# Routing weights sent with the rows, two-by-two addition, and four shared groups ahead of the experts instead of three

## The edit

The exponent of each chosen logit less the largest is now taken block by block and put behind each row, as four more words (264 become 268); the result of an expert is multiplied by that number when it is copied out of PSUM. Behind the experts the four results of a row are added two and two, in place, and one last instruction for each tile multiplies the sum by the reciprocal of the sum of the four and adds it to the row. The division of the weights ahead of the early groups is gone. Four shared groups run ahead of the experts, one among them, and three behind; `TURNS` says after which part of which group how many pairs of tiles are added up (its entries sum to 16), and each group's results are now added ahead of its last turn. The list of semaphore names is left out here.

```diff
-ROW = D + 2 * TOP
+ROW = D + 3 * TOP
...
     FB = FS // P
-    EARLY = 3
+    EARLY = 4
...
     YR = 4
+    PICK_STEPS = 4
+    WEIGHTS = 4
...
         gate_den = sb("gate_den", [P, tiles])
-        top_val = sb("top_val", [P, tiles, 8])
+        top_val = [sb(f"top_val{n}", [P, 2, 8]) for n in range(2)]
...
         meant = sb("meant", [P, 4, TOP])
-        meant_no = sb("meant_no", [P, 4, TOP])
-        back_to = sb("back_to", [P, 4])
+        meant_words = sb("meant_words", [P, 4, 2, TOP])
+        back_to = sb("back_to", [P, WEIGHTS, 4, 2])
...
         DVE_CONSTS = 2
-        MARK = {"diffs": 1, "padded": 8, "from": 31, "gate_den": 35}
+        MARK = {"padded": 7, "from": 30, "sums": 31, "gate": 34}
...
-        TURNS = ((0, 1, 0, 3), (1, 1, 0, 3), (1, 1, 0, 2), (1, 1, 1, 0))
+        TURNS = ((0, 0, 0, 3, 0), (1, 1, 1, 3, 0), (1, 1, 1, 2, 2))
...
             for i in range(tiles // 2):
-                wait(sp, "pick_step", 2 * TOP * (i - YR + 1))
+                wait(sp, "pick_step", PICK_STEPS * (i - YR + 1))
...
                     .then_inc(picked_in[i % YR], 16)
-            sp.wait_ge(S["pick_step"], TOP * tiles)
             for t in range(tiles - GT, tiles):
+                sp.wait_ge(S["pick_step"], PICK_STEPS * (t // 2 + 1))
...
                 wait(pool, "hn_ready", b + 1)
-                pool.tensor_copy(rows[:, b % RING, :, D + TOP:ROW], place_no[:, 2 * b:2 * b + 2, :]) \
+                pool.tensor_copy(rows[:, b % RING, :, D + TOP:D + 2 * TOP], place_no[:, 2 * b:2 * b + 2, :]) \
...
                 wait(pool, "named_ready", 2 * b + 2)
+                wait(pool, "weights_ready", b + 1)
...
-            for n in range(-1, blocks + 2):
+            def weights(b):
+                wait(act, "hn_ready", b + 1)
+                wait(act, "top_diff_ready", b + 1)
+                act.activation(rows[:, b % RING, :, D + 2 * TOP:ROW], top_diff[:, 2 * b:2 * b + 2, :],
+                               ACT.Exp).then_inc(S["weights_ready"], 1)
+            for n in range(-1, blocks + 3):
...
                         .then_inc(S["qt_ready"], 1)
-                if n >= blocks - 1:
+                if there(n - 3):
+                    weights(n - 3)
+                if blocks - 1 <= n < blocks + 2:
...
-            act.wait_ge(S["route_dve"], MARK["diffs"])
+            wait(act, "top_diff_ready", blocks)
...
             def store(g):
-                act.wait_ge(S["pick_step"], TOP * GT * (g + 1))
+                act.wait_ge(S["pick_step"], PICK_STEPS * (GT // 2) * (g + 1))
...
                     if f == FB - 2:
-                        while stored < min(g, weighed_by(g - 1, FB - 1) // 2):
+                        while stored < min(g, weighed_by(g - 1, FB) // 2):
...
                     wait(dve, "named_ready", 2 * (b - 1))
+                    dve.tensor_tensor(top_diff[:, 2 * b:2 * b + 2, :], top_val[b % 2][:, :, 0:TOP],
+                                      top_val[b % 2][:, :, 0:1].broadcast_to([P, 2, TOP]),
+                                      ALU.subtract).then_inc(S["top_diff_ready"], 1)
                     for j in range(2):
-                        last = dve.max_index(top_idx[b % 2][:, j, :], top_val[:, 2 * b + j, :],
+                        last = dve.max_index(top_idx[b % 2][:, j, :], top_val[b % 2][:, j, :],
...
                     for j in range(2):
-                        last = dve.max(top_val[:, 2 * b + j, :], logits[:, 2 * b + j, 0:EXPERTS])
+                        last = dve.max(top_val[b % 2][:, j, :], logits[:, 2 * b + j, 0:EXPERTS])
...
-            made_by(dve.tensor_tensor(top_diff[:, :, :], top_val[:, :, 0:TOP],
-                                      top_val[:, :, 0:1].broadcast_to([P, tiles, TOP]), ALU.subtract),
-                    "diffs")
...
             dve.wait_ge(S["route_act"], 2)
-            made_by(dve.tensor_reduce(top_sum[:, :], combine[:, :, :], AXIS.X, ALU.add))
+            made_by(dve.tensor_reduce(top_sum[:, :], combine[:, :, :], AXIS.X, ALU.add), "sums")
             n = made_by(dve.tensor_scalar(gate_den[:, :], gate_den[:, :], 1.0, None, ALU.add))
+            after(MARK["sums"])
+            made_by(dve.reciprocal(top_sum[:, :], top_sum[:, :]))
             after(n)
-            n = made_by(dve.reciprocal(shared_gate[:, :], gate_den[:, :]))
-            made_by(dve.reciprocal(top_sum[:, :], top_sum[:, :]), "gate_den")
-            after(made[0])
-            made_by(dve.tensor_tensor(combine[:, :, :], combine[:, :, :],
-                                      top_sum[:, :].unsqueeze(2).broadcast_to([P, tiles, TOP]),
-                                      ALU.mult))
+            made_by(dve.reciprocal(shared_gate[:, :], gate_den[:, :]), "gate")
+            after(MARK["gate"])
...
                 wait(dve, "down_psum", pair + 1)
-                dve.tensor_copy(down_e[u].rearrange("p s d -> p (s d)"), down_banks[pair % 2][:, :]) \
+                wait(dve, "back_to_ready", pair // 2 + 1)
+                weight = back_to[:, pair // 2 % WEIGHTS, 2 * (pair % 2):2 * (pair % 2) + 2, 1:2]
+                dve.tensor_tensor(down_e[u], down_banks[pair % 2][:, :].rearrange("p (s d) -> p s d", s=2),
+                                  weight.broadcast_to([P, 2, D]), ALU.mult) \
...
                 if step == 0:
                     for v in range(2):
                         dve.wait_ge(tile_in[u + v], 16 * tile_loads(2 * half + v))
-                    wait(dve, "meant_no_ready", half)
+                    wait(dve, "meant_words_ready", half)
                     dve.tensor_tensor(meant[:, :, :], meta[:, :, 0:TOP],
                                       tile_owner[:, first:first + 4].unsqueeze(2)
                                       .broadcast_to([P, 4, TOP]), ALU.is_equal) \
                         .then_inc(S["meant_ready"], 1)
                 if step == 1:
                     wait(dve, "meant_ready", half + 1)
-                    wait(dve, "back_ready", half)
-                    dve.tensor_tensor(meant_no[:, :, :], meant[:, :, :], meta[:, :, TOP:2 * TOP],
-                                      ALU.mult).then_inc(S["meant_no_ready"], 1)
+                    wait(dve, "back_to_ready", half)
+                    dve.tensor_tensor(meant_words[:, :, :, :],
+                                      meant[:, :, :].unsqueeze(2).broadcast_to([P, 4, 2, TOP]),
+                                      meta[:, :, TOP:3 * TOP].rearrange("p t (w k) -> p t w k", w=2),
+                                      ALU.mult).then_inc(S["meant_words_ready"], 1)
                 if step == 2:
-                    wait(dve, "meant_no_ready", half + 1)
-                    dve.tensor_reduce(back_to[:, :], meant_no[:, :, :], AXIS.X, ALU.add) \
-                        .then_inc(S["back_to_ready"], 1)
+                    wait(dve, "meant_words_ready", half + 1)
+                    wait(dve, "down_ready", 2 * (half - WEIGHTS + 1))
+                    dve.tensor_reduce(back_to[:, half % WEIGHTS, :, :], meant_words[:, :, :, :], AXIS.X,
+                                      ALU.add).then_inc(S["back_to_ready"], 1)
                 if step == 3:
                     wait(dve, "back_to_ready", half + 1)
-                    dve.tensor_tensor(back[:, first:first + 4], back_to[:, :],
+                    dve.tensor_tensor(back[:, first:first + 4], back_to[:, half % WEIGHTS, :, 0],
                                       slot_no[:, first:first + 4], ALU.max) \
                         .then_inc(S["back_ready"], 1)
...
-            def weigh(i, g):
-                wait(dve, "shared_added", GT * g)
+            def weigh(i):
+                rows_of = picked[i % YR]
+                done = PICK_STEPS * i
                 dve.wait_ge(picked_in[i % YR], 16 * (i // YR + 1))
-                for k in range(TOP):
-                    for j in range(2):
-                        t = 2 * i + j
-                        tile = tile_of(t)
-                        if k > 0:
-                            wait(dve, "pick_step", 2 * TOP * i + 2 * (k - 1) + j + 1)
-                        dve.scalar_tensor_tensor(tile, picked[i % YR][:, j, k, :],
-                                                 combine[:, t, k:k + 1], tile, ALU.mult, ALU.add) \
-                            .then_inc(S["pick_step"], 1)
+                dve.tensor_tensor(rows_of[:, :, 0:2, :], rows_of[:, :, 0:2, :], rows_of[:, :, 2:4, :],
+                                  ALU.add).then_inc(S["pick_step"], 1)
+                wait(dve, "pick_step", done + 1)
+                dve.tensor_tensor(rows_of[:, :, 0, :], rows_of[:, :, 0, :], rows_of[:, :, 1, :],
+                                  ALU.add).then_inc(S["pick_step"], 1)
+                wait(dve, "pick_step", done + 2)
+                for j in range(2):
+                    t = 2 * i + j
+                    tile = tile_of(t)
+                    dve.scalar_tensor_tensor(tile, rows_of[:, j, 0, :], top_sum[:, t:t + 1], tile,
```

(20 more changed lines are left out.)

## The computation

```python
x = x + xattn(layernorm(x), ctx, ...)         # 64 sequences x 64 rows x 256
h = layernorm(x)
logits = h @ router_weight.T                  # 32 experts
topv, topi = top_k(softmax(logits), 4)
topv = topv / sum(topv)                       # so only exp(logit - largest) matters
act = silu(h @ w_gate[e]) * (h @ w_up[e])     # 96 wide, e = each of the four
out = sum over the four of topv * (act @ w_down[e])
shared = (silu(h @ sw_gate) * (h @ sw_up)) @ sw_down   # 512 wide
x = x + out + sigmoid(h @ sgate_w) * shared
```

## The kernel as it stood

| | before |
|---|---|
| device time, median of three | 583.53 us |
| profiled execution, its own time | 583.61 us |
| its span in the trace | 581.8 us |
| PE busy | 564.4 us (97%) |
| DVE busy | 353.5 us (61%) |
| ACT busy | 249.0 us (43%) |
| POOL busy | 315.2 us (54%) |
| DMA, mean over the span | 179 GB/s |

### Its profile

How to read it: one execution, slowest core, us unless ns; L and a number is a source line. 1 busy time by engine, 2 the same in 40 slices (tenths; PEclk the granted TensorE clock), 3 DMA queues, 4 the chain that set the end, 5 groups by cost and what they waited for, 6 DMA issues and landing times.

```text
span 581.8 us, 13182 instructions
## 1 busy us (share of the span) xinstructions
PE 564.4 (97%) x3980; PEld 444.3 (76%) x3980; DVE 353.5 (61%) x1153; ACT 249.0 (43%) x627; POOL 315.2 (54%) x531
## 2 busy tenths in 40 slices
PE   8999999999999898999999999999999999989997
PEld 7999999999997563658777778777888886546554
DVE  4557677767775646413454655555555555299994
ACT  4655544544564222014555556565555652000110
POOL 3113888888888888840365655555566557300000
PEclk9999999999999989999999999999999999999999
DMA  6884765565544682233455555546555542598933
GB/s 201 276 268 137 245 223 180 166 219 181 166 143 153 165 231 102 85 102 105 140 176 166 156 153 165 165 148 173 159 175 159 160 129 100 200 371 323 332 145 128
DMA packets 65907, 104.35 MB, mean 179 GB/s; under 512 B 9808, under 2 KB 52816, under 8 KB 65744
## 3 DMA queue, kind: packets, MB, share of 16 engines
q1 hardware_dynamic: 48112, 63.62, 36.5%
q0 software_dynamic: 12672, 35.14, 16.5%
q10 hardware_dynamic: 5056, 4.75, 2.5%
HBM read 59.84 MB, written 43.65 MB: 178 GB/s over the span
## 4 chain that ended last, share of the span: by engine, by line
PE 61%; POOL 18%; issue 9%; DVE 5%; DMA 3%; SPq 2%; ACT 1%; POOLq 0%; ACTq 0%; DVEq 0%
PE bank L669 13%; POOL sent L433 12%; PE bank L883 11%; PE bank L910 9%; PE bank L691 7%; PE bank L855 5%; PE bank L879 4%; DVE resid L1397 3%; PE bank L893 3%; PE bank L907 2%; PE bank L662 2%; SPq L330 2%; DMA resid<-x 1%; POOL h_rstd L405 1%; PE bank L921 1%
## 5 line engine op out<-in xcount | busy, mean ns | idle before, releaser
L475 POOL DMA_INDIRECT returned<-arena,back x136 | 132.5, 974 | 113.1 <-DVE back L1323 65.6
L433 POOL DMA_INDIRECT sent<-rows,slot x128 | 128.5, 1004 | 23.5 <-issue 18.5
L669 PE MATMUL bank<-hnt,ws_gu 128*128 128x512 f32 x256 | 117.8, 609 | 1.2 <-DVE slot_prod L1097 1.0
L669 PEld LDWEIGHTS bank<-hnt,ws_gu 128*128 128x128 f32 x256 | 49.1, 194 | 56.2 <-issue 52.0
L883 PE MATMUL bank<-w_gu,arena 128*128 x416 | 79.0, 327 | 0.4 <-ACT arena L565 0.4
L883 PEld LDWEIGHTS bank<-w_gu,arena 128*128 128x128 f32 x416 | 66.0, 190 | 0.6 <-issue 0.6
L565 ACT COPY arena<-bank 128x512 f32<-128x512 f32 x68 | 39.4, 581 | 62.1 <-PE bank L855 62.1
L1279 DVE TENSOR_TENSOR arena<-bank,arena 128x192 f32<-128x192 f32 x68 | 24.2, 356 | 67.9 <-ACT arena L571 67.8
L494 ACT ACTIVATE act_t<-bank 128x512 f32<-128x512 f32 x28 | 16.7, 597 | 111.0 <-PE bank L669 111.0
L1397 DVE SCALAR_TENSOR_TENSOR resid<-arena,combine,resid 128x256 f32<-128x256 f32 x128 | 51.6, 482 | 8.2 <-DMA arena<-returned 8.2
L593 ACT COPY hnt<-w_gu 128x384 f32 x128 | 56.0, 512 | 0.0
(11 more groups left out here) (178 smaller groups left out, 953.8 us busy)
## 6 DMA issues: line engine op xcount, KB each, us to landing
arena<-returned SPq DMA_DIRECT2D x16, 1024.0 KB, 6.5
rows<-sent SPq DMA_DIRECT2D x104, 132.0 KB, 2.2
w_gu<-w_gate_up SPq DMA_DIRECT2D x16, 384.0 KB, 4.8
sent<-rows SPq DMA_DIRECT2D x1, 4224.0 KB, 15.8
rows<-sent SPq DMA_DIRECT2D x128, 33.0 KB
resid<-x SPq DMA_DIRECT2D x16, 256.0 KB, 5.1
att_plain<-ctx_t SPq DMA_DIRECT2D x16, 256.0 KB
att_plain<-ctx SPq DMA_DIRECT2D x16, 256.0 KB, 3.0
```

The costliest lines, as they stand in the source:

```text
L433: pool.indirect_dma_start(out=sent, out_offset=bass.IndirectOffsetOnAxis(ap=slot[:, 2 * b + j, k:k + 1], axis=0), in_=rows[:, u, j, :], in ...
L475: pool.indirect_dma_start(out=returned, out_offset=bass.IndirectOffsetOnAxis(ap=back[:, t:t + 1], axis=0), in_=down_e[u][:, s, :], in_offs ...
L669: last = pe.matmul(bank[:, :], ws_gu[:, c, at:at + P], hnt[:, c, 512 * g:512 * g + 512], start=(c == 0), stop=(c == DC - 1))
```

## Forecast, written ahead of the run

It took TensorE to bound the kernel ahead of the experts and VectorE behind them: 507.3 + 69 - 4.4 - 2.7 + 21 = 590 us, with 2.5 and 2 us more about 594; it expected 593 us, 585 to 600, slower.

## On the chip

New time over old: 1.0105, so slower.

The changed kernel takes 589.44 us, the median of ten executions (588.03 to 590.51), against 583.16 us for ten of the kernel before: a ratio of 1.0105, 95% interval 1.0087 to 1.0122, so some 6.3 us slower. The profiled execution took 590.84 us, its span is 589.1 us.

The account below looks back on a forecast made before the run.

Parts of the forecast that it names:

- the forecast mechanism: Behind the experts: VectorE's unchanged amount of summing begins a group later, with nothing behind it to hide it; 593 us expected.
- the sum came to 594: Whole kernel: VectorE through at 590 us, plus 2.5 us for the last store and 2 us from span to device time.
- Ahead of the experts TensorE alone sets the pace, so a fourth group costs 20.65 us.: Ahead of the experts: little idle time on TensorE, a group costs 13.73 + 6.92 = 20.65 us, experts start some 21 us later.
- Behind them VectorE is the bound and starts 21 us later.: Behind the experts: VectorE, which began its sums at 507.34 us before, starts 21 us later and is through at 590 us.
- A sum for 256 rows takes 3.05 us.: Sums behind the experts: four dependent steps, 1.2 + 0.7 + 0.4 + 0.5 us and 0.25 of waits, against 3.2 us.
- VectorE has 69 - 4.4 - 2.7 us to do from its first sum on.: Behind the experts: 69 us of VectorE work, less 4.4 us for one group fewer and 2.7 us for cheaper sums.
- Weights in the rows cost 1 or 2 us at most, as table switches.: Near the end of attention: exponentials add some activation table switches, 1 or 2 us at most; PSUM copy keeps its size.
- The strongest way to the other side, 581 us if a sum ran in clearly under 2.5 us.: Behind the experts: sums clearly under 2.5 us for 256 rows make TensorE the bound again, its stall gone; about 581 us.

## Afterwards

### Why the prediction was right

The change is slower, as forecast, and the forecast mechanism is in the trace: VectorE sets the end. But that mechanism is only about half of the loss. It was forecast at about 11 us (the sum came to 594, against 583) and cost 3.5; a loss in attention that was put at next to nothing cost 3.8. That the sum of the two came near is luck: without attention's 3.8 us the changed kernel would have taken about 585.6 us (589.4 less 3.8, an estimate), 2.5 us more than before.

**Main cause of the measured 6.3 us: two losses of like size. The weights in the rows make attention 3.8 us longer. And a shared group moved ahead of the experts costs its full 20.6 us there and gets back only 17.1 us behind them (86.8 to 69.7), because VectorE, not TensorE, then sets the end: 3.5 us.** These 7.3 us are the difference of the two profiled executions; the medians, 589.44 and 583.16, differ by 6.3. The runs that separate the two:

- The group moved alone, with the old weights and sums, made the kernel 8.8 us slower (592.79 against 583.99). The stretch behind the experts then gave back 11.4 us (75.4 us long); the two-by-two sums shorten it by another 5.7.
- Weights and sums alone, with three groups ahead, cost 5.0 us (588.96 against 583.99); in the profiled execution attention alone was 5.4 us longer, and with the group moved alone 0.6. The sums bring next to nothing while TensorE has four groups behind the experts (87.5 us there, against 86.8 before; 1.7 us of the 87.5 are a lower granted clock). So on top of weights and sums the group adds 1.3 us by the medians, which is not clear of noise.

Point by point:

- *Ahead of the experts TensorE alone sets the pace, so a fourth group costs 20.65 us.* Right: the experts' loads could start at 261.25 us, TensorE came to them at 289.3. From the end of attention to the experts it took 20.6 us more.
- *Behind them VectorE is the bound and starts 21 us later.* Right as to the bound: the chain stays on VectorE from its first sum, and TensorE was through at 577.8 us, VectorE at 586.4. With one of the two additions left out, 20 us less work for it, the stretch fell only from 69.7 to 66.8 us; so VectorE is the bound, by 2.9 us. The start was mis-sized: its first sum starts at 531.68 us against 507.34, 24.3 us later, since attention's 3.8 us come on top of the group.
- *A sum for 256 rows takes 3.05 us.* Mis-sized: 2.78. The lengths were right (1.22 + 0.69 + 0.88 with two overlapping), but the waits between dependent steps were put at 0.25 us together, and each costs 0.03 or 0.04. Over 16 sums that is 4.3 us.
- *VectorE has 69 - 4.4 - 2.7 us to do from its first sum on.* Mis-sized too: the 69 us counted all products of the stretch, but four of the twelve that are left now run before the first sum, while it waits for its load, 2.8 us. With a start 3.3 us later, sums 4.3 us shorter and these 2.8, the end of VectorE comes out at 590.2 + 3.3 - 4.3 - 2.8 = 586.4 us, as measured.
- *Weights in the rows cost 1 or 2 us at most, as table switches.* This step failed, in size and in mechanism. Attention became 3.8 us longer, all of it before the table switches. Of this, 1.9 us (146.9 to 148.8 us from the third block's copy to the last's) is the exponential's place in ScalarE's order, 0.21 us in front of a copy that TensorE waits for, in each block: with it three copies later most blocks were 11.35 to 11.4 us apart again instead of 11.57, though the total (588.95 us) didn't show it. Another 1.55 us is the second block, 11.6 us long before and 13.15 after; four unused words in the rows of the kernel before cost 1.9 us by themselves (585.78 against 583.85) and lengthened the same block to 12.95. The last 0.4 us lies ahead of that block and is not explained.
- *The strongest way to the other side, 581 us if a sum ran in clearly under 2.5 us.* It would not have been reached. With one addition less, so with sums far under 2.5 us, the kernel took 587.09 us: two sums are left for after TensorE's last group, and attention's loss stays. Nor did TensorE's wait of 2.6 us go where four groups stay behind: with the cheaper sums it was 2.2.

The Trainium skill, "ScalarE: Activation LUTs", section "What ACT_TABLE_LOAD costs", puts a switch to another table set at about 1.28 us for the load and 1.38 us more for a drain. The trace agrees with the first figure and shows nothing of the second. ScalarE near the end of attention in the changed kernel (timeline, start us, length us):

```profile
195.75 0.21 ACT L509 ACTIVATE rows<-top_diff 128x8 f32<-128x8 f32 x1
195.98 1.28 ACT L498 ACT_TABLE_LOAD   x1
197.27 0.60 ACT L498 ACTIVATE act_t<-bank 128x512 f32<-128x512 f32 x1
```

The load begins 0.02 us after the instruction ahead of it ends, and the next begins 0.01 us after the load. One load stands at 186.29 us and two in each of the three blocks behind it, and the delay against the kernel before doesn't grow over them: the shared products beside them start at 182.96, 192.63, 202.08 and 209.70 us, against 179.14, 188.80, 198.25 and 205.84, 3.8 to 3.9 us late each time.

### What to carry to other kernels

Moving work from one side of a stage to the other gains only where the engine that does it has idle time on the new side. Where it is busy there, the move costs the full length of the work (20.6 us here), and at best the old side gives that back. Here it gave back 17.1 us with the cheaper sums and 11.4 with the old ones, since a second engine was close behind: in the kernel before, VectorE waited only 5.2 us for TensorE ahead of its last additions. Price both engines for the stretch that is left, counting from when each can start, and count only the work that can't run before that. And a cheap instruction put into every block goes where its engine waits anyway, not ahead of a copy that the bounding engine needs: 0.21 us in each block came to 1.9 us of attention there, though moving it did not show in the time of the whole. And where a forecast comes near, compare it stage by stage: here one term was 7.5 us too large and another 3.8 too small.

### What the runs showed of the hardware

- VectorE's instructions that wait for the one directly ahead start 0.03 to 0.04 us after it has ended (532.90 to 532.93 us), while those that wait only for the one two places ahead start before the last has ended: eight of 0.48 us each take 3.25 us, so they start 0.4 us apart. Splitting a chain into four dependent, wider steps lost less than expected: 2.78 us against 3.2 for eight narrow ones over the same words. The Trainium skill, "VectorE: DVE Perf Modes", section "The DRAIN you can't avoid", says that a semaphore after each operation costs nothing over one after the last. No run here takes the semaphores away. What the trace shows is that a semaphore after each narrow one doesn't keep them from overlapping, and that a wait for the instruction directly ahead does.
- Granted clock in the early shared groups (a share of 2.4 GHz; a mean below 1.00 is a stretch partly at 1.2 GHz). The last products of the first group have a mean of 0.72 before and 0.55 after, those of the second 0.80 and 1.00; the eight matmuls of that first stretch took 5.40 and 6.72 us, the sixteen later ones 8.76 and 7.06. The two nearly cancel here. Windows before, then after (from:to, length, busy time and count of each engine, granted clock, DMA share, GB/s):

```profile
205.00:211.00 6.00, 5.49 (x13) 2.33 (x13) 3.31 (x13) 1.64 (x3) 5.17 (x18) 0.72 1.08 252
...
228.80:237.50 8.70, 8.70 (x17) 3.77 (x18) 7.53 (x30) 1.19 (x2) 6.53 (x25) 0.80 0.21 79
```

```profile
209.70:216.50 6.80, 6.80 (x11) 2.81 (x11) 2.94 (x13) 5.11 (x7) 6.05 (x19) 0.55 0.79 193
...
234.00:241.00 7.00, 7.00 (x17) 2.91 (x16) 6.66 (x29) 1.19 (x2) 5.14 (x17) 1.00 0.24 88
```

In both kernels TensorE had pauses in the stretch ahead of the fall (3.42 us busy of 5.00 before, 7.10 of 9.70 after). Pauses alone don't foretell it: with one addition left out TensorE was busy for 6.50 of 9.10 us there, and the eight matmuls ran in 3.70 us at 1.00; from attention to the experts it then took 89.6 us, against 91.2 in the changed kernel. The clock is thus a source of a us or so between kernels that do the same work, and between executions of one: of the 15 executions of the kernel before, those with a mean granted clock of 0.992 or more took 583.2 to 584.5 us, those with 0.991 took 584.6 to 585.7.
- Rows of 1,072 bytes instead of 1,056 in a table in DRAM delayed a load beside its first write by more than their 1.5%: 1.3 us more of wait in one block (2.80 against 1.48), with nothing else changed but two fills of the unused words at the start; the whole took 1.9 us more.
